# Larger body tiles, matrix products paced by GpSimd, and another split of the sums

**Trace summary.** The page is one execution under the profiler, slowest core; times in us unless marked ns, Lnnn a source line. Parts: engine busy times, 40 slices in busy tenths (PEclk is TensorE's granted clock), DMA queues, the critical chain, the costliest instruction groups (busy, mean ns, idle before and its releaser), DMA issues.

```text
span 137.8 us, 1161 instructions
## 1 busy us (share of the span) xinstructions
PE 96.0 (70%) x408; PEld 27.8 (20%) x408; DVE 87.3 (63%) x104; ACT 1.9 (1%) x3; POOL 88.9 (64%) x106
## 2 busy tenths in 40 slices
PE   0529988758738978578577577587587586598880
PEld 0002322212202313113112112122122122131230
DVE  0027757758638577577577577577577586599863
ACT  3000000000000000000000000000000000000010
POOL 2029758658637577577577577586586586589850
PEclk9999999999996899999999999999999999999999
DMA  5999999999999999999999999999999999999702
GB/s 152 394 439 414 419 465 409 419 455 419 404 444 439 404 434 455 404 414 472 404 414 452 424 404 434 450 404 434 445 414 414 460 419 409 414 427 405 309 10 76
DMA packets 4567, 54.73 MB, mean 397 GB/s; under 512 B 510, under 2 KB 766, under 8 KB 1362
## 3 DMA queue, kind: packets, MB, share of 16 engines
q1 hardware_dynamic: 4418, 54.53, 93.8%
q10 hardware_dynamic: 144, 0.13, 0.3%
HBM read 54.40 MB, written 0.26 MB: 397 GB/s over the span
## 4 chain that ended last, share of the span: by engine, by line
DMA 79%; POOL 13%; issue 2%; SPq 1%; DVE 1%; PE 0%; POOLq 0%; DVEq 0%
DMA ring<-in_packed_dram 79%; POOL total L273 13%; SPq L135 1%; PE sum_ps L183 0%; POOLq L57 0%; POOL total L298 0%; DVE turned L234 0%; SPq L129 0%; DVE result L245 0%; DVEq L57 0%; DVE inverse L237 0%; DVE factor L241 0%; POOLq L272 0%; SPq L134 0%; DVE positive L238 0%
## 5 line engine op out<-in xcount | busy, mean ns | idle before, releaser
L151 PE MATMUL acc<-ring 128*64 128x512 f32 x352 | 84.5, 626 | 32.8 <-DMA ring<-in_packed_dram 32.8
L273 POOL TENSOR_TENSOR total<-total,ring 128x336 f32<-128x336 f32 x86 | 77.4, 900 | 34.3 <-DMA ring<-in_packed_dram 29.2
L204 DVE TENSOR_TENSOR run_sum<-run_sum,ring 128x688 f32<-128x688 f32 x86 | 75.9, 882 | 36.3 <-DMA ring<-in_packed_dram 34.1
L151 PEld LDWEIGHTS acc<-ring 128*64 128x64 f32 x352 | 24.4, 142 | 93.7 <-DMA ring<-in_packed_dram 52.0
L151 PE MATMUL acc<-tail_x 128*64 128x512 f32 x32 | 7.5, 602 | 0.8 <-DMA tail_x<-in_packed_dram 0.8
L273 POOL TENSOR_TENSOR total<-total,tail_x 128x336 f32<-128x336 f32 x8 | 7.2, 899 | 1.0
L204 DVE TENSOR_TENSOR run_sum<-run_sum,tail_x 128x688 f32<-128x688 f32 x8 | 7.1, 883 | 1.1 <-DMA tail_x<-in_packed_dram 0.5
L209 DVE TENSOR_TENSOR run_sum<-ring 128x688 f32<-128x688 f32 x1 | 0.9, 883 | 9.5 <-DMA ring<-in_packed_dram 9.5
L278 POOL TENSOR_TENSOR total<-ring 128x336 f32<-128x336 f32 x1 | 1.6, 1579 | 8.0 <-DMA ring<-in_packed_dram 8.0
L151 PE MATMUL acc<-head_x 84*64 84x512 f32 x4 | 2.0, 1086 | 4.3 <-DMA head_x<-in_packed_dram 4.3
L151 PEld LDWEIGHTS acc<-tail_x 128*64 128x64 f32 x32 | 2.0, 136 | 6.1 <-DMA tail_x<-in_packed_dram 3.5
(11 more groups left out here) (19 smaller groups left out, 4.8 us busy)
## 6 DMA issues: line engine op xcount, KB each, us to landing
ring<-in_packed_dram SPq DMA_DIRECT2D x22, 2176.0 KB, 42.8
tail_x<-in_packed_dram SPq DMA_DIRECT2D x3, 1088.0 KB, 46.8
tail_x<-in_packed_dram SPq DMA_DIRECT2D x2, 544.0 KB, 40.4
head_x<-in_packed_dram SPq DMA_DIRECT2D x1, 357.0 KB
near_x<-in_packed_dram SPq DMA_DIRECT2D x1, 288.0 KB, 31.3
far_x<-in_packed_dram SPq DMA_DIRECT2D x1, 256.0 KB, 27.4
out_dram<-result SPq DMA_DIRECT2D x1, 128.0 KB, 1.8
out_dram<-result ACTq DMA_DIRECT2D x1, 128.0 KB, 1.8
```

The source lines that it names most:

```text
L151: mm = nc.tensor.matmul(acc[DIM * h:DIM * (h + 1), :], tile[0:k, c, BATCH:WIDTH], tile[0:k, c, HALF * h:HALF * (h + 1)], start=first, stop ...
L204: nc.vector.tensor_tensor(sums[0:k], sums[0:k], quarters(x)[:, :, 0:SHARE], ALU.add).then_inc(dve_added, 1)
L273: nc.gpsimd.tensor_tensor(sums[0:k], sums[0:k], quarters(x)[:, :, SHARE:QUARTER], ALU.add).then_inc(pool_added, 1)
```

**Timings so far.**

| | before |
|---|---|
| time, median of 3 runs | 139.74 us (139.57 to 139.85) |
| profiled execution: time / span | 139.63 us / 137.8 us |
| mean granted TensorE clock | 0.988 |
| PE / DVE / POOL busy | 96.0 / 87.3 / 88.9 us |
| DMA | 54.73 MB in 4567 packets, mean 397 GB/s |
| chain of waits, share of the span | transfers of `ring` 79%, GpSimd's additions (L273) 13% |
| transfer queue of the inputs | 93.8% of 16 engines' span |

**Task.**

```python
# r_inputs: (1024, 12500) f32, embeddings: (12500, 64) f32
out = jnp.matmul(inputs, embeddings)
s = jnp.sum(inputs, axis=-1, keepdims=True)
out = jnp.where(s > 0, out / s, jnp.zeros_like(out))
```

**Change tried.** Eight body tiles of eight chunks (34816 bytes a partition) are followed by six of four; the chunks in all stay 88. The ring has four buffers of eight chunks. In every large tile but the first, TensorE multiplies chunk c (c > 0) only after GpSimd has added c chunks of that tile. VectorE takes 180 of each 256 columns of the sums, GpSimd 76.

```diff
-SLOTS = 9
-BODY_SIZE = 4
-BODY = 22
+SLOTS = 4
+BODY_SIZE = 8
+SIZES = [8] * 8 + [4] * 6
+BODY = len(SIZES)
...
-    for _ in range(BODY):
-        add("body", BODY_SIZE, P, BODY_SIZE * WIDTH)
+    for c in SIZES:
+        add("body", c, P, c * WIDTH)
...
-    SHARE = 172
+    SHARE = 180
...
         def added_count(n):
-            return BODY_SIZE * (n + 1)
+            return sum(SIZES[:n + 1])
...
-                sp.dma_start(ring[n % SLOTS][:].rearrange("p c w -> p (c w)"), source(body[n])
+                sp.dma_start(ring[n % SLOTS][:, 0:SIZES[n], :].rearrange("p c w -> p (c w)"), source(body[n])
...
-                for c in range(BODY_SIZE):
+                for c in range(SIZES[n]):
+                    if 0 < n and 0 < c and SIZES[n] == BODY_SIZE:
+
+                        pe.wait_ge(pool_added, added_count(n - 1) + c)
                     mm = multiply(ring[n % SLOTS], c)
```

More of the change, by code:

```diff
@@ L216, in _ @@
                     dve.wait_ge(landed[n % SLOTS], 16 * (n // SLOTS + 1))
-                for c in range(0 if n else 2, BODY_SIZE):
+                for c in range(0 if n else 2, SIZES[n]):
                     add(ring[n % SLOTS][:, c, 0:BATCH])
```

**Predicted.** The prediction took the transfers to bound the kernel and subtracted packets and end: 139.74 - 0.45 - 0.2 = 139.1 us. It gave 8 in 10 between 137.9 and 140.2 us.

**After the run.** The kernel now needs 0.69% less time.

| | before | after |
|---|---|---|
| time, median of 4 runs each | 139.78 us (139.57 to 139.85) | 138.75 us (138.71 to 138.81) |
| profiled execution: time / span | 139.63 / 137.8 us | 138.71 / 136.9 us |
| mean granted TensorE clock | 0.988 | 0.944 |
| PE / DVE / POOL busy | 96.0 / 87.3 / 88.9 us | 99.0 / 90.5 / 82.1 us |
| packets of the inputs' queue | 4418 | 3266 |

The ratio is 0.9931, with a 95% interval of 0.9915 to 0.9947: the kernel became 1.03 us faster. The span became 0.9 us shorter, although TensorE and VectorE are busy for longer and TensorE's clock is lower in the profiled execution. The queue moved 1152 packets fewer, 72 on each of 16 engines: of the eight transfers that are gone, each had eight rows and one packet of under 512 bytes on every engine.

A forecast was written before the change was run, and what follows sets the result against it.

The forecast's parts named there:

- The transfers bound the kernel: Where the change acts: transfers take 79% of the chain of waits, DMA share 1.00 and more, no engine busy throughout.
- The packets, 0.45 us forecast: Body transfers: 64 fewer packets on each of 16 engines, at most 1.9 us in all, a quarter counted: 0.45 us.
- The bound of 0.03 us a packet: Tail: two chunks took 2.72 us, 0.12 us above half of four chunks' 5.20, so at most 0.03 us per packet.
- The end, 0.2 us forecast: Last additions: GpSimd's falls about 0.08 us, its backlog vanishes, VectorE finishes near 132.9 us; gain 0.2 us.
- TensorE's hold moves nothing: Large tiles: at GpSimd's pace TensorE still finishes eight chunks in about 8 us of the 10.4 between tiles.
- Four slots of eight keep the queue full: Ring: three tiles stay queued, some 31 us, so the queue doesn't run dry; first large tile lands 5.2 us later.
- The way to the slower side: Long waits between large tiles lower TensorE's clock, products at about half speed trail into the tail; near 141 us, slower 0.18.

**Why the prediction was right, and where its sum was short.**

The kernel became faster by 1.03 us, 139.78 to 138.75 us; 139.1 us had been forecast, with a gain of 0.65 us. The main cause is that the transfers, which bound the kernel, need 0.08 us less for each pair of four-chunk tiles that became one tile of eight: large tiles land 10.32 us apart, pairs of small ones took 10.40. Eight such mergers bring 0.64 us by the last body tile. The other share of the sums brings 0.2 us at the very end. Together these are 0.84 us. The spans of the two profiled executions differ by 0.9 us, and on another chip the changed kernel without TensorE's waits was 0.78 us faster than the kernel before; what the medians show beyond 0.84 us was not traced.

- **"The transfers bound the kernel": right.** With TensorE's granted clock down from 0.988 to 0.944 and VectorE busy for 3.2 us more, the time still fell with the landings. The large tiles and TensorE's waits alone, with the share put back, gave 138.97 against 139.52 us.
- **The packets, 0.45 us forecast: the mis-sized term.** Measured were 0.64 us. The prediction put the whole saving on the packets, 64 fewer on each engine at a quarter of at most 0.03 us, about 7 ns each. With every chunk as a packet of its own, set off by a gap of 64 bytes in SBUF, large tiles landed 10.69 us apart, which is 6.7 ns for each of the 56 more packets on an engine. So the price of a packet was close, and 64 of them are 0.43 us. What the sum left out is that a transfer has a price as well. Two small transfers added behind each tile cost 0.034 to 0.053 us each, 0.02 to 0.04 of it beyond bytes and one packet. Times eight that is 0.14 to 0.30 us, where 0.21 was missing.
- **The bound of 0.03 us a packet rested in part on scatter.** It came from a tile of two chunks that took 2.72 us in the tail. In the profiles of all eight kernels, whose tail transfers are the same, this interval lies anywhere from 2.63 to 2.76 us. It is also why the products of the last half tile started 0.72 us sooner and not 0.64: the changed kernel had 2.63 us there, but 2.76 us without TensorE's waits.
- **The price stood in the trace before.** The last two single chunks of the tail took 2.71 us together (127.94 to 130.65 us), so four chunks in four transfers would take 5.42 us by this, where a tile of four took 5.20. That is an estimate of 0.07 us for each of the three further transfers with its packets, and 0.6 us for eight. The prediction compared the single chunk (1.36 us) only with the pairs, and took their likeness as the reason to count a quarter.
- **The two prices beside a page.** The Trainium skill, DMA: Bandwidth & Descriptors, section Why small descriptors are slow (HBM only), gives each packet a fixed overhead of about three cycles on the engine's internal bus, and each operation 32 bytes of descriptor. At that page's 850 MHz and 27.2 bytes per ns this is an estimate of 4.7 ns; the runs show 6.0 to 6.7 ns, here on packets of 4352 bytes and more, and the measurement decides. The Trainium skill, on the same page, section Anatomy of one DMA — SWDGE (gpsimd) path, calls the semaphore write nearly free, about one cycle; for these transfers, issued by SyncE, 0.02 to 0.04 us remained for each, and no run here shows what part of it is the semaphore write.
- **The end, 0.2 us forecast: right.** GpSimd's addition fell from 900 to 829 ns and its backlog vanished, VectorE's rose from 882 to 916 ns and it became the last. From the last products to the sums passed 0.98 us in place of 1.19. The share changed alone gave 139.34 against 139.52 us.
- **"TensorE's hold moves nothing": right.** The hold is TensorE's waits for GpSimd inside a large tile. Without it the kernel took 138.74 us against 139.52 us before, the same ratio as with it (0.9939 and 0.9931). With it a large tile's products took 7.43 us at the upper level of the clock, where about 8 us had been reckoned.
- **"Four slots of eight keep the queue full": right.** Landings stay 10.32 us apart, and 5.20 us for the small tiles; a large tile lands 33.1 us after its issue (median). The first one landed 5.05 us later than before (14.54 and 9.49 us), and VectorE already waited for the second.
- **The way to the slower side**, products at the lower clock that trail into the tail, did not come. The clock did fall in large tiles (0.83 from 46 to 56 us), and their products took 8.63 in place of 7.43 us, but a large tile lands only every 10.32 us. From 98.6 to 119 us the granted clock was 1.00, the upper level, so nothing trailed into the tail.

**What to carry to other kernels.**

Where transfers bound a kernel, read the intervals between landings for two tile sizes: the difference is the rate, and what is left is a fixed price per transfer and its packets. Here that price was 0.08 us a transfer, with its packets, against 5.12 us of bytes, worth 0.6 us over eight mergers. The ring still held four transfers and six small tiles followed before the end; what larger tiles give without these no run shows. Price the transfer and the packet apart, and don't rest a bound on a single interval of the tail.

**What the runs showed that was not expected.**

- Four chunks more, at the same number of packets and transfers, cost 10.32 - 5.20 = 5.12 us for 2.228 MB, which is 435.2 GB/s or 27.2 bytes per ns on each of 16 engines. By the Trainium skill, DMA: Bandwidth & Descriptors, section Where 436 GB/s comes from, the ceiling is 435.2 GB/s, and the trace agrees within the rounding of the 5.12 us. The 442 and 456 GB/s of windows of 10 and 11 us stand beside DMA shares of 1.03 and 1.06, more than the engines' whole time, so such short windows give no rate. The same section of the Trainium skill says that about 358 GB/s of the HBM bind such a transfer; this core, running alone, moved 430 GB/s from 47 to 102 us, so for a core alone the measurement decides against that bound.
- A gap of 64 bytes within the rows in SBUF delayed the first tile to 16.76 us (two packets a row) and 17.24 us (eight), in place of 14.54. The further packets explain 0.05 and 0.37 us of it by their price; the other 2.2 and 2.3 us were not traced to a cause. With two packets a row the 1.2 us stall near 40 us was absent, and the times of its ten executions lay from 139.40 to 141.38 us.
- The stall near 40 us, of 1.2 to 1.6 us, stands in the profile of every kernel here but the one with two packets a row. No run isolated it.
